# Expert weights spread by DMA instead of by TensorE, and rows normalised by ScalarE, in an attention and mixture-of-experts kernel

## What was changed

The pick matmuls and their matrix go. SyncE stores each tile's turned weights (32 experts by 512 tokens, 64 KB) in DRAM and loads them back with each row repeated on 64 partitions: four groups of four pairs, two DMAs of 512 KB for each group, 4 MB for each tile, into buffers that attention used. A group of the next tile is issued after VectorE has finished that group's units in the current tile. VectorE now multiplies silu (which ScalarE writes into PSUM) by the loaded weight first and then adds the up bias and multiplies. Routing is done tile by tile, and the turned weights are copied one tile ahead. The rows of tiles 2 to 7 are normalised by ScalarE (scale and bias for each row), which GpSimd makes with four small operations in a chain; before, GpSimd made one and VectorE normalised. The core of the diff:

```diff
-        weight3 = sb("weight3", [P, BLOCKS, 3 * EXPERTS])
...
-        gs = probs[:, 0:2 * HALF].rearrange("p (r t) -> p r t", r=2)
...
-        pick_raw = [wq[0:2 * EXPERTS, :, :], wo[0:2 * EXPERTS, :, :]]
-        pick = qT_hl[:, :, :].rearrange("p a (u n) -> p (a u) n", n=P)
+        weight4 = wq
+        flat = probs[0:EXPERTS, 6 * HALF:8 * HALF].rearrange("p (r t) -> p r t", r=2)
+        wide = [f32(part).rearrange("p (j t) -> p j t", j=GROUP) for part in (
+            qT_hl[:, :, :].rearrange("p a t -> p (a t)"), kT_hl[:, :, :].rearrange("p a t -> p (a t)"),
+            wo_hl[:, :, :, :].rearrange("p a h e -> p (a h e)"),
+            arena[:, 6 * UNITS * P:6 * UNITS * P + GROUP * HALF])]
+        flat_out = nc.dram_tensor("flat_out", [BATCH * TILES, GROUPS, GROUP, 2, HALF], F32, kind="Internal").ap()
...
-        weight_ps = [scores[1][:, 0:HALF], scores[1][:, HALF:]]
+        gs_ps = [scores[1][:, 0:HALF], scores[1][:, HALF:]]
...
-            sp.wait_ge(wq_split, BATCH * HEADS)
-            sp.wait_ge(q_split, CREDIT + BATCH * HEADS * 2)
-            for k in range(2):
-                sp.dma_start(pick_raw[k], pick_in[:, k * HEADS:(k + 1) * HEADS, :]).then_inc(pick_loaded, 16)
             od = out.rearrange("b (n p) e -> p (b n) e", p=P)
-            with sp.Fori(0, BATCH * TILES) as t:
-                sp.wait_ge(out_done, t + 1)
+
+            def flatten(t, r):
+
+                wait_apart(sp, attn_in, ATTN_IN, (weight_flat, t + 1))
+                sp.dma_start(flat_out[row(t)].rearrange("a g j e t -> (a g j e) t"), flat[:, r, :])\
+                    .then_inc(flat_stored, 16)
+                wait_apart(sp, attn_in, ATTN_IN, (flat_stored, 16 * (t + 1)))
+
+            def widen(t, g):
+                for e in range(2):
+                    sp.dma_start(wide[g][e * INNER:(e + 1) * INNER, :, :],
+                                 flat_out[row(t), g, :, e, :].broadcast_to([INNER, GROUP, HALF]))\
+                        .then_inc(widened[g], 16)
+
+            def store(t):
+                wait_apart(sp, attn_in, ATTN_IN, (out_done, t + 1))
                 sp.dma_start(od[:, bass.ds(t * 4, 4), :], x[:, bass.ds(t * 4, 4), :]).then_inc(stored, 16)
+
+            def spread(t, r):
+
+                flatten(t, r)
+                for g in range(GROUPS):
+                    wait_apart(sp, attn_in, ATTN_IN, (hidden, (t - 1) * UNITS + GROUP * (g + 1)))
+                    widen(t, g)
+                store(t - 1)
+
+            flatten(0, 0)
+            sp.wait_ge(score_mm, BLOCKS * BATCH * HEADS)
+            widen(0, 0)
+            widen(0, 1)
+            sp.wait_ge(y_mm, 2 * BATCH)
+            widen(0, 2)
+            widen(0, 3)
+            spread(1, 1)
+            with sp.Fori(0, BATCH - 1) as b:
+                spread(b * TILES + 2, 0)
+                spread(b * TILES + 3, 1)
+            store(BATCH * TILES - 1)
...
             def rstd2(n, many):
 
-                wait_apart(pool, ffn_in, FFN_IN, (ln2_step, n * 3 + 3))
+                wait_apart(pool, ffn_in, FFN_IN, (ln2_step, 2))
                 pool.tensor_tensor(rstd[:, 0:many], var_eps[:, 0:many], minus_half[:, 0:many], ALU.pow)\
+                    .then_inc(rstd2_done, 1)
+
+            def rescale2(n):
+
+                wait_apart(pool, ffn_in, FFN_IN, (ln2_step, n + 2))
+                pool.tensor_scalar(var_eps[:, 0:4], mv[:, 0:4, 1], LN_EPS, 1.0, ALU.add, ALU.mult)\
+                    .then_inc(offset_step, 1)
+                wait_apart(pool, ffn_in, FFN_IN, (offset_step, n * 3 - 2))
+                pool.tensor_tensor(rstd[:, 0:4], var_eps[:, 0:4], minus_half[:, 0:4], ALU.pow)\
+                    .then_inc(offset_step, 1)
+                wait_apart(pool, ffn_in, FFN_IN, (offset_step, n * 3 - 1))
+                pool.tensor_tensor(offset[:, 0, :], mv[:, 0:4, 0], rstd[:, 0:4], ALU.mult).then_inc(offset_step, 1)
+                wait_apart(pool, ffn_in, FFN_IN, (offset_step, n * 3))
+                pool.tensor_scalar(offset[:, 1, :], offset[:, 0, :], -1.0, 1.0, ALU.mult, ALU.mult)\
+                    .then_inc(rstd2_done, 1)
...
                     if ahead and p == 4:
-                        rstd2(t + 1, 4)
+                        rescale2(t + 1)
...
-            pool.wait_ge(score_mm, BLOCKS * BATCH * HEADS)
-            pool.memset(f32(pick), 0.0).then_inc(pick_done, 1)
             pool.wait_ge(ffn_in, FFN_IN)
             rstd2(0, BLOCKS)
             split_x2(0, 0)
-            pool.wait_ge(pick_loaded, 32)
-            pool.wait_ge(pick_done, 1)
-            for k in range(2):
-                pool.tensor_scalar(pick[0:2 * EXPERTS, k * HEADS:(k + 1) * HEADS, :], pick_raw[k], 1.0, 1.0,
-                                   ALU.mult, ALU.mult).then_inc(pick_done, 1)
...
                 dve.wait_ge(silu_done, g + 1)
+                if p < PAIRS:
+                    if p % GROUP == 0:
+                        wait_apart(dve, ffn_in, FFN_IN, (widened[p // GROUP], 32 * (t + 1)))
+                    dve.tensor_tensor(prod[:, r, :], gs_ps[r], wide[p // GROUP][:, p % GROUP, :], ALU.mult)\
+                        .then_inc(prod_done, 1)
+                    dve.wait_ge(prod_done, t * PAIRS + p + 1)
                 dve.wait_ge(up_mm, g + 1)
-                if p == PAIRS:
-                    dve.wait_ge(act_split, CREDIT + g - 1)
-                    dve.scalar_tensor_tensor(hf[:, r, :], up_ps[r], b2[:, 1, p:p + 1], gs[:, r, :], ALU.add, ALU.mult)\
-                        .then_inc(hidden, 1)
-                    return
-                dve.scalar_tensor_tensor(prod[:, r, :], up_ps[r], b2[:, 1, p:p + 1], gs[:, r, :], ALU.add, ALU.mult)\
-                    .then_inc(prod_done, 1)
                 dve.wait_ge(act_split, CREDIT + g - 1)
-                dve.wait_ge(prod_done, t * PAIRS + p + 1)
-                dve.tensor_tensor(hf[:, r, :], prod[:, r, :], weight_ps[r], ALU.mult).then_inc(hidden, 1)
+                dve.scalar_tensor_tensor(hf[:, r, :], up_ps[r], b2[:, 1, p:p + 1], prod[:, r, :], ALU.add, ALU.mult)\
+                    .then_inc(hidden, 1)
...
-                        if p == 6:
-                            normalise2(t + 2, t + 1, (0, 1))
-                        if p == 7:
-                            normalise2(t + 2, t + 1, (2, 3))
-                        if p == 9:
+                        if p == 11:
                             add_br(t + 2, u)
-                        if u == 1:
-                            if p == 10:
-                                top_eight(b + 1)
-                            if p == 11:
-                                choose(b + 1)
-                            if p == 12:
-                                invert(b + 1)
-                            if p == 13:
-                                weigh(b + 1, 0)
-                            if p == 14:
-                                weigh(b + 1, 1)
-                    if more and p == 15:
+                        if p == 13:
+                            top_eight(t + 2, u)
+                        if p == 14:
+                            choose(t + 2, u)
+                        if p == 15:
+                            invert(t + 2, u)
+                        if p == 16:
+                            weigh(t + 2, u)
+                    if more and p == 6:
...
+            def normalise2(t, n):
+
+                wait_apart(act, ffn_in, FFN_IN, (rstd2_done, n + 1))
+                for k in range(4):
+                    last = act.activation(xn[:, k, :], x[:, row(t * 4 + k), :].rearrange("p a e -> p (a e)"),
+                                          ACT.Identity, bias=offset[:, 1, k:k + 1], scale=rstd[:, k:k + 1])
+                last.then_inc(xn2_done, 1)
...
             def high_weight(t, r, bank=misc_ps):
                 act.wait_ge(weight_turned, t + 1)
-                act.activation(weightT[0:3 * EXPERTS, r, :], bank[0:3 * EXPERTS, :], ACT.Copy).then_inc(weight_high, 1)
+                act.activation(flat[:, r, :], bank[0:EXPERTS, :], ACT.Copy).then_inc(weight_flat, 1)
+                act.activation(weightT[:, r, :], bank[:], ACT.Copy).then_inc(weight_high, 1)
...
             def silu(t, p, r):
                 g = t * UNITS + p
-                if p >= 2 or not is_first(t):
+                if p == PAIRS:
                     act.wait_ge(hidden, g - 1)
+                elif p >= 2:
+                    act.wait_ge(prod_done, t * PAIRS + p - 1)
+                elif p == 0 and not is_first(t):
+                    act.wait_ge(prod_done, t * PAIRS)
+                to = prod[:, r, :] if p == PAIRS else gs_ps[r]
                 act.wait_ge(gate_mm, g + 1)
-                act.activation(gs[:, r, :], gate_ps[r][:], ACT.Silu, bias=b2[:, 0, p:p + 1]).then_inc(silu_done, 1)
+                act.activation(to, gate_ps[r][:], ACT.Silu, bias=b2[:, 0, p:p + 1]).then_inc(silu_done, 1)
...
                     if more and p == 7:
                         high_x2(t + 1, r1)
-                    if ahead and p == 8:
```

(108 more changed lines are left out.)

1 line of the change is left out of this document (removed).

## The computation

```python
h = layernorm(x) * (1 + cb) + sb                    # cb, sb, gb: one value per column and batch
aff = sigmoid(h @ Wr + br)                          # (tokens, 32)
top_v, top_i = top_k(aff, 8)
w_full = zeros; w_full[token, top_i] = top_v / (sum(top_v) + 1e-9)
shared = (silu(h @ Wg_s + bg_s) * (h @ Wu_s + bu_s)) @ Wd_s + bd_s
gate = silu(einsum("th,ehi->eti", h, Wg) + bg)
up = einsum("th,ehi->eti", h, Wu) + bu
down = einsum("eti,eih->eth", gate * up, Wd) + bd
x = x + gb * (shared + einsum("te,eth->th", w_full, down))
```

## Baseline

| | before |
|---|---|
| median of 3 runs | 1076.68 us (1074.11 to 1076.73) |
| profiled execution | 1074.5 us, span 1072.7 us |
| TensorE matmul busy | 1023.2 us, 95% of the span |
| VectorE busy | 816.8 us, 76% |
| ScalarE busy | 648.3 us, 60% |
| GpSimd busy | 543.8 us, 51% |
| busy from 800 to 1000 us (TensorE, VectorE, ScalarE, GpSimd) | 193.8, 147.0, 113.3, 111.3 us |
| ScalarE table loads in the expert stage | 8, 1283 ns each |
| bytes moved by DMA | 10.75 MB |

### One profiled run, no edit

One profiled execution on the slowest core, in us unless ns is written; L12 is line 12 of the kernel. 1 busy time (PEld: TensorE's weight loads), 2 busy tenths in 40 slices (PEclk: granted clock), 3 DMA queues, 4 the chain that ended last, 5 costly groups with the idle time before them and its releaser, 6 DMA issues.

```text
span 1072.7 us, 20967 instructions
## 1 busy us (share of the span) xinstructions
PE 1023.2 (95%) x5556; PEld 859.4 (80%) x5556; DVE 816.8 (76%) x2056; ACT 648.3 (60%) x1328; POOL 543.8 (51%) x607
## 2 busy tenths in 40 slices
PE   5999999999999999999999999988999999999997
PEld 4788888888888788888888888767877877777886
DVE  5788887688878688788777888878687677777664
ACT  2666665466666466667556676656565565556554
POOL 4554544545454444554345544426655555555554
PEclk9999999999999999999999999999999999999999
DMA  8000000000000000000000000000000000000000
GB/s 286 2 0 0 0 0 1 1 0 0 0 0 0 0 0 0 0 0 0 0 1 2 0 0 0 20 1 1 1 11 11 1 10 10 0 10 1 11 11 10
DMA packets 12742, 10.75 MB, mean 10 GB/s; under 512 B 2048, under 2 KB 11808, under 8 KB 12320
## 3 DMA queue, kind: packets, MB, share of 16 engines
q1 hardware_dynamic: 12704, 10.30, 3.1%
HBM read 8.20 MB, written 2.10 MB: 10 GB/s over the span
## 4 chain that ended last, share of the span: by engine, by line
PE 76%; DVE 12%; issue 5%; ACT 2%; POOL 2%; DMA 1%; DVEq 0%; SPq 0%; POOLq 0%; ACTq 0%
PE mixed L330 21%; PE turned L1179 11%; PE scores L330 9%; PE turned L330 8%; PE scores L1167 7%; PE scores L1169 6%; PE scores L1168 6%; PE project L330 5%; DVE probs L577 2%; DVE probs L866 2%; PE scores L1326 2%; DVE pT_hl L596 2%; DVE probs L870 1%; POOL pT_hl L504 1%; DVE yT L771 1%
## 5 line engine op out<-in xcount | busy, mean ns | idle before, releaser
L330 PE MATMUL mixed<-pT_hl,v_hl 128*128 128x512 f32 (+3 forms) x1152 | 283.1, 363 | 10.9 <-DVE pT_hl L596 10.9
L962 ACT ACTIVATE pT_hl<-turned 128x512 fp32r<-128x512 f32 (+3 forms) x384 | 183.9, 489 | 118.2 <-PE turned L1179 107.2
L504 POOL TENSOR_TENSOR pT_hl<-probs,pT_hl 128x512 fp32r<-128x512 f32 x136 | 176.0, 1295 | 146.2 <-ACT pT_hl L1058 145.9
L433 POOL TENSOR_SCALAR probs<-probs,rtotal 128x512 f32<-128x512 f32 (+6 forms) x224 | 165.4, 743 | 156.1 <-DVE rtotal L583 154.2
L596 DVE TENSOR_TENSOR pT_hl<-turned,pT_hl 128x512 fp32r<-128x512 f32 (+3 forms) x384 | 206.8, 552 | 18.5 <-ACT pT_hl L962 15.2
L330 PEld LDWEIGHTS mixed<-pT_hl,v_hl 128*128 128x128 f32 x1152 | 185.3, 189 | 41.4 <-DVE pT_hl L596 21.1
L954 ACT ACTIVATE probs<-probs,nmax 128x512 f32<-128x512 f32 (+6 forms) x224 | 160.3, 717 | 34.9 <-DVE nmax L577 34.9
L577 DVE CUSTOM_DVE_ANT_0 probs<-scores,fence 128x512 f32<-128x512 f32 (+6 forms) x224 | 152.3, 684 | 37.7 <-PE scores L1169 36.1
L1179 PE MATMUL turned<-eye,probs 128*128 128x128 f32 x1152 | 175.3, 274 | 1.5 <-issue 1.0
L1179 PEld LDWEIGHTS turned<-eye,probs 128*128 128x128 f32 x1152 | 138.5, 140 | 29.5 <-DVE pT_hl L596 3.5
L866 DVE SCALAR_TENSOR_TENSOR probs<-scores,b,probs 128x512 f32<-128x512 f32 x128 | 95.8, 749 | 81.1 <-PE scores L330 69.4
(11 more groups left out here) (141 smaller groups left out, 1445.0 us busy)
## 6 DMA issues: line engine op xcount, KB each, us to landing
x<-in_L_attn_x_dram SPq DMA_DIRECT2D x4, 512.0 KB, 7.5
out_dram<-x SPq DMA_DIRECT2D x8, 256.0 KB, 2.3
w<-in_L_ffn_Wg_dram SPq DMA_DIRECT2D x1, 1024.0 KB, 7.0
w<-in_L_ffn_Wu_dram SPq DMA_DIRECT2D x1, 1024.0 KB, 7.3
w<-in_L_ffn_Wd_dram SPq DMA_DIRECT2D x1, 1024.0 KB, 9.1
wq<-in_L_attn_Wq_dram SPq DMA_DIRECT2D x1, 512.0 KB, 5.2
peT<-in_pe_dram SPq DMA_DIRECT2D x1, 512.0 KB, 5.4
qT<-in_L_attn_Wo_dram SPq DMA_DIRECT2D x1, 512.0 KB, 6.5
```

Of the source, the lines that this page charges most:

```text
L330: mm = pe.matmul(to, left[a], right[c], start=first and n == 0, stop=last and n == 2)
L433: pool.tensor_scalar(probs[:, at], probs[:, at], rtotal[:, i:i + 1], 1.0, ALU.mult, ALU.mult)\
L504: pool.tensor_tensor(act_hl[:, LO, z, :], hf[:, r, :], f32(act_hl[:, HI, z, :]), ALU.subtract)\
L962: act.activation(pT_hl[:, HI, s % RING, at], turned[s % 2][:, at], ACT.Copy).then_inc(p_high, 1)
```

## Timing with the edit

Change in run time: -3.3%.

The changed kernel takes 1040.26 us (median of 4 runs, 1039.70 to 1040.82) against 1076.20 us (4 runs, 1074.11 to 1076.73). The ratio is 0.9666, 95% interval 0.9649 to 0.9683: 36 us faster, where 23.7 us were forecast, and just under the forecast range of 1041 to 1072 us.

The account below looks back on a forecast made before the run. The prediction took TensorE to bound the expert stage. From 1076.7 us it took 29.4 for the pick matmuls and added 4 for the start and 2 for table loads, normalising cancelling: 1053 us, range 1041 to 1072 us.

Parts of the forecast that it names:

- the stalls of VectorE's normalising and the waits for GpSimd's chain cancel: Normalising rows: VectorE's stalls of some 2 us per tile go, GpSimd's chain holds ScalarE some 4 us against 3 slack; net zero.
- 128 x 0.23 = 29.4 us come off the path: Expert stage on TensorE: removing 128 pick matmuls of 0.23 us saves 29.4 us; a unit goes from 2.32 to 2.09 us.
- the start costs 3 to 5 us: Start of expert stage: copy, small store and two 512 KB loads make VectorE's first product 3 to 5 us later.
- the sigmoid's table loads cost 2 us: ScalarE loads sigmoid tables in each tile, not each second one; slack mostly absorbs it, leaving 2 us.
- The way to a slower kernel: Repeated-row loads at 12 us per MB make a tile 48 us instead of some 40, about 1120 us; chance of slower 0.07.

## Afterwards

### Why the prediction was wrong

The direction and the bound held: TensorE set the pace and still does. The forecast was 1053 us with a range of 1041 to 1072 us; measured were 1040.26 us. The main cause of the 36 us is the 128 pick matmuls that left TensorE: with as many matmuls put back into the changed kernel it took 1062.79 us (+22.5). The second is that VectorE no longer normalises rows: with VectorE normalising again the changed kernel took 1050.33 us (+10.1).

- **Step "the stalls of VectorE's normalising and the waits for GpSimd's chain cancel".** This is the step that failed. It was worth 8 to 10 us, not 0: with ScalarE normalising put alone into the kernel of before it took 1067.22 us against 1077.27 us (ratio 0.9906, 0.9873 to 0.9939), and in the profiles the expert stage changed by 7.7 us, both there and in the changed kernel. The gain was sized about right, at some 2 us in each of six tiles, of which these 8 to 10 us were left; the price was not. The new chain was taken as four operations of 1.13 us, the mean of GpSimd's power operation. The other three took 0.20 us each, and the chain took 2.1 us and held ScalarE for 0.97 us, which delayed TensorE's starts by 0.2 us in each tile. The forecast's own figures (4 us against 3 us of slack, so 1 us over, against 2 us of stalls) did not cancel either. What the stalls were was seen only in part: two of VectorE's operations took 2.36 us beside GpSimd's low part and 0.60 us without it, and the products behind them came late.
- **Step "128 x 0.23 = 29.4 us come off the path".** The mechanism was right, the size too large: 22.5 us. A matmul did take 0.23 us in each unit, which went from 2.32 to 2.09 us. But the shorter unit uncovers delays, mostly of ScalarE: about 0.8 us in each tile, in which groups of matmuls start 0.80 to 0.98 us apart instead of 0.70 us. With the matmuls back, these slips were gone and a tile took 2.84 us more, not 3.68 us. No idle time is shown for them, so they must be read from start times. At the start of the stage and in the first tile, where TensorE waits for others, the matmuls cost less still.
- **The routing was left out of the sum.** TensorE waited 3.5 us in before for the routing weights. The change computes them a tile at a time and transposes them five units into the next tile, and that wait is gone. It was not tested alone. The kernel of before with ScalarE normalising took 1067.22 us, and the changed kernel with the matmuls put back 1062.79 us: these 4.4 us (2.6 us by the profiles) are the new routing and the new place of the transpose and order of VectorE's products, less what the first load costs.
- **Step "the start costs 3 to 5 us", 4 us in the sum.** Right for VectorE's first product, too large for the time. From the weights turned to the first product with them it took 10.4 us (714.50 to 724.94) against 7.4 us before (716.43 to 723.83), 3.0 us more. Without the wait for the first load the kernel took 1038.13 us, so the load costs 2.1 us (3.1 us by the profiles). The loads of 512 KB landed in 5.9 to 7.3 us (medians of the four buffers), where the sum had 9.1 us for 1 MB, two of them side by side.
- **Step "the sigmoid's table loads cost 2 us".** They are part of the 0.8 us of slips in each tile; slips of 0.28 and 0.10 us stand right behind a pair of loads (1.28 us each). They weren't measured alone.
- **The way to a slower kernel, loads that can't keep up,** did not come. Without the loads of seven tiles the kernel took 1041.65 us, no less than with them. The 36.4 us that the forecast gave 4 MB were more than its tile of 35.5 us, so they did not fit by its own figures. A tile takes 38.9 us, and the DMA engines were busy for 52% of it. Nor do 7 tiles of 8 us more give 1120 us; 1053 + 56 is 1109 us.

In a chain of kernels that each add a part of the change, the normalising gave 10.1 us, the rest without the matmuls 4.4 us and the matmuls 22.5 us, 37 us together (by the expert stages of the profiles 7.7, 2.6 and 21.5 us, 31.8 together). So the forecast fell short although its largest term was 6.9 us too large: the step that was to cancel and the routing outweighed it. The profile of before shows 1.0 us of TensorE idle at 694 us that the changed kernel doesn't have. The kernel of before with ScalarE normalising has it too (1.0 us at 697 us), and it keeps the pick matrix, which GpSimd fills with zeros just ahead of this (692.04 to 693.85 us in before); the changed kernel with the matmuls put back uses no such matrix and doesn't have it. The cause stays open, as no run separated it. The start of the stage moved between 718.9 and 723.8 us over all profiles, so that 1 or 2 us ahead of it say little.

### What to carry to other kernels

Where one engine is the bound, work of it that another path can do comes off at its spacing, but count what the shorter unit uncovers: put the work back as a dummy to see its real price. Before moving a small elementwise operation, look at the spread of its durations, not at the mean: if it takes 0.3 us alone and up to 1.5 us beside GpSimd, as VectorE's normalising did here, another engine can be worth more than its busy time says. DMA queues that stand idle can repeat rows over partitions; what is left to pay is the first load, 2 to 3 us here.

### What the runs showed of the hardware

- VectorE's normalise operation (128x128, fp32, both operands in SBUF, per-partition scalars) is held up by GpSimd's low part (128x512, two operands in SBUF): a pair of them took 2.36 us beside it, ended within 0.1 us of GpSimd's, and took 0.60 us without it. ScalarE did four such rows in 1.65 us, the first 1.07 us of them beside a low part.
- GpSimd's time for 128x4 elements depends on the operation: 1.02 us for a power, 0.20 us (up to 0.23 us on average) for an add, a multiply or a product of two tensors.
- 115 GB/s of DMA traffic beside TensorE busy for 39.85 of 40 us changed the mean duration of none of the three groups compared by more than 2 ns (GpSimd 1294 to 1292, VectorE 685 and 685, ScalarE 654 to 653).
- The loads read each 2 KB row 64 times from DRAM, and two DMAs of 512 KB side by side landed in 5.9 to 7.3 us (medians of the four buffers).
- TensorE's granted clock fell to its lower level (0.50 of full speed) once in the expert stage in seven of the eight profiles (the last 4 us of the span left out), for 3 to 4 us: in the changed kernel around 721 us, behind a wait of 1.75 us, where three matmuls took 1.28 us instead of 0.70 us. With VectorE normalising and the transpose at unit 8 it fell four times, and the mean over the run was 0.992 instead of 0.997.
- The two table loads around a sigmoid took 1.28 us each, with the sigmoid's 0.31 us between them and nothing else. The Trainium skill, page ScalarE: Activation LUTs, section What ACT_TABLE_LOAD costs, puts a switch at about 2.66 us, of which 1283 ns are the load and the rest a drain; here the load agrees and the drain is not seen: both loads and the sigmoid ran from 831.11 to 834.03 us, with ScalarE busy up to 831.09, so that the two switches took 2.6 us.
